# The up projection of an expert's last tile over 128 columns where only its first half is filled

## The chip, the cores and the metric

The kernel runs on one core of a Trainium2 chip. The metric is the device time in microseconds from launch to end; three runs of the kernel before gave 713.33, 713.6 and 719.42 us, with a median of 713.6 us. A core has five engines that run side by side and wait for each other by semaphores: PE (matmuls), DVE (vector), ACT (activations), POOL (GpSimd, here also the issuer of the indirect DMAs) and SP (issuer of the plain DMAs).

## The reference, cut to what matters

The program is one transformer layer over x of shape (4, 512, 256): a gated linear attention with its own dense MLP, and then a mixture of experts. Only the second part is touched. There, 2048 tokens of width D = 256 are normalised, eight experts (E = 8) get a score for each token, the two best (K = 2) are taken, and each expert's output is added with its weight:

```python
logits = xf @ gate_w + gate_b
top_val, top_idx = jax.lax.top_k(logits, K)
gate_score = jax.nn.softmax(top_val, axis=-1)
...
h = jax.nn.gelu(xf @ w1 + b1, approximate=False)
y = h @ w2 + b2
return (acc + y * w[:, None], None)
```

w1 is 256 x 1024 (the up projection) and w2 is 1024 x 256 (the down projection).

## The kernel before, in words

The first part (attention, dense MLP, routing of each batch) writes the normalised rows to DRAM and a routing table in which every expert has its tokens in columns of 128. In the expert stage, a tile is PAIR = 2 such columns, TILE = 256 tokens, of one expert. An expert gets as many tiles as its columns need, at least one (MIN_TILES), so its last tile may have only its first column filled; its second half then belongs to no token, and the scatter at the end writes nothing for it. How many tiles there are is known only on the chip: DVE counts the tokens, makes the running sum cum_f of tiles per expert and writes two versions of it into `bounds` (lines 1557 and 1558: the first tile of the next expert, and the last tile of this one, "less=1"), and into `full` a flag for each expert that is 1 where the last tile has both halves (line 1560). PE, ACT and DVE wait until the three writes are done (`bounds_ready`, 3) and then load these numbers into registers, one load for each (`first_tile`, line 384, whose load is line 389; on PE also line 954 for the flag, `both`). PE only then waits for the packed table and turns its first tile.

For each tile i the stages are: POOL gathers the tile's 256 rows (`fetch`, line 585), DVE copies them (`hand_over`, line 1579), PE transposes them in four matmuls (`turn`, line 908, matmul at line 915), ACT and DVE split the transposed tile into a high and a low part (`x_high`, `x_low`, lines 1168 and 1574), PE runs the up projection (`fc1`, line 918), ACT applies GELU and rounds (`gelu`, `hid_high`), DVE makes the low part (`hid_low`), PE runs the down projection once for each half of the tile (`fc2_half`, line 929), DVE adds the bias and weighs (`add_bias`, `weigh`, lines 1593 and 1600), and POOL adds the rows into the output with an indirect DMA (`add_rows`, line 595). A weighed tile may be written only when POOL has released its buffer (`y_free`, line 600), which it does when the scatter-add before has landed.

Each product of the two projections is three matmuls of type float32r (`product`, lines 363 to 366: high by high, high by low, low by high). In the up projection the weights are the stationary operand (128 x 128) and the 256 tokens stream: 8 blocks of the hidden width by 2 blocks of D by 3 products, 48 matmuls, the first four blocks into `up_ps`, the other four into `mix_ps`. In the down projection the tokens are stationary, and each half is 8 x 3 = 24 matmuls; the first half goes to `ring`, the second to `res_ps`.

PE's order is fixed by hand: up projection of a tile, transposes of the one after it, down projection of the tile before. Within an expert this is a loop on the chip (line 966); across a border the up projection of the new expert's first tile comes ahead of the down projection of the old expert's last (`fc2_last`, line 942). There the flag is already in use: `fc2_last` leaves the second half out where `both` is 0, with a test on PE at line 945 and one at 947. POOL's order is: first half's scatter-add, the gathers of the tile four ahead, second half's scatter-add.

```python
def fc1(before, e):
    ...
    last = product(fc1_out[f], [w[:, kb, f * P:(f + 1) * P] for w in ew1[e % 2]],
                   [z[:, kb, :] for z in xT], kb == 0, kb == KB - 1)
...
def fc2_last(i, e):
    fc2_half(i, e, 0)
    with pe.If(both[e] > 0):
        fc2_half(i, e, 1)
```

Of the kernel before, what the change touches and what calls it, by code (L numbers as in the profile page):

```python
# [8 lines left out]
I32 = mybir.dt.int32  # L9
# [9 lines left out]
def build(nc, x, Wq, Wk, Wkg1, Wkg2, bkg2, Wv, Wg, bg, Wo, ln1_w, ln2_w, W1, W3, W2,  # L19
# [40 lines left out]
    with ExitStack() as ctx:  # L60
        def sb(name, shape, dt=F32, scope=ctx):
            return scope.enter_context(nc.sbuf_tensor(name, shape, dt))
# [24 lines left out]
        b2_bc = sb("b2_bc", [P, E, D])  # L87
        bounds = sb("bounds", [P, 2, E + 1], I32)
        eps = sb("eps", [P, 1])
# [273 lines left out]
        def product(dst, a, b, start, stop, **kw):  # L363
            nc.tensor.matmul(dst, a[0], b[0], start=start, stop=False, **kw)  # L364
            nc.tensor.matmul(dst, a[0], b[1], start=False, stop=False, **kw)  # L365
            return nc.tensor.matmul(dst, a[1], b[0], start=False, stop=stop, **kw)  # L366
# [17 lines left out]
        def first_tile(eng, e, less=0):  # L384

            if e == 0:
                return 0 - less
            most = 2 * T // TILE + MIN_TILES * E
            return eng.value_load(bounds[0:1, less, e:e + 1], min_val=MIN_TILES - less, max_val=most)

# [241 lines left out]
        def _(pe):  # L632
# [284 lines left out]

            def fc1(before, e):

                pe.wait_ge(xT_lo, before + 2)  # L920
                for half in range(2):
                    late(pe, gelu_done, FB * before + FB // 2 * (1 + half))
                    for f in range(FB // 2 * half, FB // 2 * (half + 1)):
                        for kb in range(KB):
                            last = product(fc1_out[f], [w[:, kb, f * P:(f + 1) * P] for w in ew1[e % 2]],
                                           [z[:, kb, :] for z in xT], kb == 0, kb == KB - 1)
                    last.then_inc(fc1_ps, 1)

            def fc2_half(i, e, h):
# [8 lines left out]
            def fc2(i, e):  # L938
                for h in range(PAIR):
                    fc2_half(i, e, h)  # L940
# [9 lines left out]

            pe.wait_ge(bounds_ready, 3)
            starts = [first_tile(pe, e) for e in range(E)]
            lasts = [first_tile(pe, e + 1, less=1) for e in range(E)]
            both = [pe.value_load(full[0:1, e:e + 1], min_val=0, max_val=1) for e in range(E)]
            pe.wait_ge(packed, E)
            turn(0, first=True)
            for e in range(E):
                before = lasts[e - 1] if e > 0 else -1
                pe.wait_ge(ew1_split, e + 1)
                fc1(before, e)  # L960
                turn(before + 2)
                if e > 0:
                    fc2_last(before, e - 1)
                pe.wait_ge(ew2_split, e + 1)
                with pe.If(lasts[e] > starts[e]):
                    with pe.Fori(starts[e], lasts[e]) as i:
                        fc1(i, e)
                        turn(i + 2)
                        fc2(i, e)
            fc2_last(lasts[E - 1], E - 1)  # L970
# [3 lines left out]
        def _(act):  # L974
# [214 lines left out]

            act.wait_ge(bounds_ready, 3)  # L1190
            starts = [first_tile(act, e) for e in range(E)]
# [23 lines left out]
        def _(dve):  # L1215
# [341 lines left out]
            for less in range(2):  # L1557
                V.tensor_scalar(bounds[:, less, 1:E + 1], cum_f[:], float(-less), None, ALU.add).then_inc(bounds_ready, 1)
            dve.wait_ge(bounds_chain, 7)
            V.tensor_scalar(full[:], full_f[:], 0.0, None, ALU.is_equal).then_inc(bounds_ready, 1)  # L1560
            dve.wait_ge(bounds_ready, 3)

# [99 lines left out]
```

## Time and profile before

| what | value |
|---|---|
| runs | 713.33, 713.6, 719.42 us; median 713.6 us |
| the profiled execution's own time | 718.2 us |
| its span, from the first to the last instruction | 716.1 us |
| expert stage (first transposes to the end) | 435.0 to 716.1 us |
| mean granted clock of PE | 0.846 of full speed |

A profile shows one execution. Engines run side by side, so their busy times don't add up; a row that ends in "[0.78 <-PEq L949]" says how long the engine had been idle before it and what ended that. PEq, POOLq, DVEq are the sequencers of the engines, which load registers, test and wait. A matmul's row gives its start and a modelled length; since matmuls are pipelined, the distance from one start to the next is what a matmul costs in a stream.

### The profile page before, as it was taken

What the parts mean: (1) busy time and instruction counts of PE and PEld (TensorE: products, weight loads), DVE (VectorE), ACT (ScalarE), POOL (GpSimd) and SP (SyncE); (2) the same over time, 40 slices, a digit from 0 to 9 for tenths busy, and PEclk for the clock granted to TensorE, in tenths of its full rate; (3) what the DMA queues carried; (4) which work ended last, traced back from release to release, by engine and by line L of the source; (5) the groups of instructions that cost most, each with busy time, mean ns of one, the idle gap of its engine ahead of it and who ended that gap; (6) DMA issues with size and microseconds to landing.
All of it is one profiled execution on the core that took longest, in us unless ns stands there. A gap on an engine that the chain in (4) does not pass through costs nothing.

```text
span 716.1 us, 10116 instructions
## 1 busy us (share of the span) xinstructions
PE 537.7 (75%) x3266; PEld 444.9 (62%) x3266; DVE 421.0 (59%) x738; ACT 278.2 (39%) x494; POOL 298.0 (42%) x258
## 2 busy tenths in 40 slices
PE   1845777969787697887679505999999996899940
PEld 1512355745655456565368404999999996899940
DVE  4699556875678846798345423534553455757430
ACT  2621261144421435212154104555654565666430
POOL 3054214330137511276115044254656565565644
PEclk9955587988879879799679656999999999999985
DMA  6400000100110000100040413222342345454321
GB/s 209 173 0 1 0 30 30 31 0 30 59 59 1 0 29 29 59 1 1 29 146 2 143 57 103 74 44 44 93 103 46 42 99 155 140 158 96 46 40 20
DMA packets 31694, 43.43 MB, mean 61 GB/s; under 512 B 5653, under 2 KB 26154, under 8 KB 31530
## 3 DMA queue, kind: packets, MB, share of 16 engines
q1 hardware_dynamic: 22282, 32.39, 13.2%
q0 software_dynamic: 9376, 10.57, 8.5%
q8 instruction: 21, 0.34, 0.2%
q14 instruction: 15, 0.12, 0.1%
HBM read 29.90 MB, written 10.16 MB: 56 GB/s over the span
## 4 chain that ended last, share of the span: by engine, by line
issue 26%; PE 25%; DVE 16%; DMA 12%; POOL 11%; ACT 7%; POOLq 1%; DVEq 1%; SPq 1%; ACTq 0%
DMA out_dram<-y_out,row_out 11%; PE up_ps L364 4%; POOL landing L591 4%; DVE kv L1274 4%; PE up_ps L365 3%; PE up_ps L366 3%; DVE state L1277 3%; POOL qs L533 3%; POOL row_in L588 3%; PE res_ps L742 2%; PE mix_ps L800 2%; DVE prod L1311 2%; PE mix_ps L724 2%; PE ring L733 1%; ACT hT L1082 1%
## 5 line engine op out<-in xcount | busy, mean ns | idle before, releaser
L533 POOL TENSOR_TENSOR qs<-state,q_sb 128x512 f32<-128x512 f32 x64 | 86.6, 1355 | 216.0 <-DVE state L1277 213.8
L604 POOL DMA_INDIRECT out_dram<-y_out,row_out x42 | 84.5, 2012 | 41.6 <-DVE y_out L1605 33.1
L1277 DVE TENSOR_TENSOR_SCAN state<-decay,kv 128x512 f32<-128x512 f32 x64 | 93.3, 1457 | 6.7 <-DVE kv L1274 5.6
L1188 ACT CAST hidT<-hid 128x1024 fp32r<-128x1024 f32 x42 | 42.1, 1053 | 65.3 <-PE res_ps L366 60.7
L541 POOL DMA_INDIRECT routing_table<-record,where x32 | 41.0, 1281 | 49.7 <-DVE where L1408 42.8
L364 PE MATMUL up_ps<-xT,ew 128*128 128x256 f32 x168 | 50.3, 300 | 14.1 <-DVE xT L1576 13.3
L591 POOL DMA_INDIRECT landing<-normed_rows,row_in x48 | 49.6, 1033 | 25.8 <-POOL row_in L588 17.2
L1082 ACT CAST hT<-prod 128x512 fp32r<-128x512 f32 x24 | 14.9, 620 | 116.7 <-DVE prod L1311 116.7
L1590 DVE TENSOR_TENSOR hidT<-hid,hidT 128x1024 fp32r<-128x1024 f32 x42 | 49.5, 1221 | 11.5 <-ACT hidT L1188 11.5
L364 PE MATMUL ring<-ew,hidT 128*128 128x256 f32 x168 | 48.6, 289 | 2.7 <-DVE hidT L1590 2.7
L365 PE MATMUL up_ps<-xT,ew 128*128 128x256 f32 x168 | 49.3, 294 | 0.0
L366 PE MATMUL up_ps<-xT,ew 128*128 128x256 f32 x168 | 49.2, 293 | 0.0
L1274 DVE TENSOR_TENSOR kv<-ring,k_sb 128x512 f32<-128x512 f32 x64 | 43.2, 675 | 7.8 <-PE ring L710 7.2
L724 PE MATMUL mix_ps<-qs,pick 128*32 128x512 f32 x128 | 24.7, 854 | 30.3 <-POOL qs L533 28.6
L365 PE MATMUL ring<-ew,hidT 128*128 128x256 f32 x168 | 46.8, 279 | 0.0
L366 PE MATMUL ring<-ew,hidT 128*128 128x256 f32 x168 | 46.8, 279 | 0.0
L366 PE MATMUL mix_ps<-xT,ew 128*128 128x256 f32 x168 | 46.7, 278 | 0.0
L364 PE MATMUL mix_ps<-xT,ew 128*128 128x256 f32 x168 | 46.7, 278 | 0.0
L365 PE MATMUL mix_ps<-xT,ew 128*128 128x256 f32 x168 | 46.6, 277 | 0.0
L364 PE MATMUL up_ps<-zn2T,w 128*128 128x512 f32 x96 | 44.8, 467 | 1.1 <-DVE zn2T L1304 0.7
L364 PEld LDWEIGHTS up_ps<-xT,ew 128*128 128x128 f32 x168 | 34.7, 206 | 15.5 <-issue 15.5
L709 PE MATMUL ring<-vT,spread 128*128 128x512 f32 x64 | 32.7, 511 | 14.0 <-DVE kv L1274 14.0
(238 smaller groups left out, 1576.0 us busy)
## 6 DMA issues: line engine op xcount, KB each, us to landing
raw_e<-in_L_ffn_fc_w_dram SPq DMA_DIRECT2D x16, 1024.0 KB, 5.8
xin<-in_L_attn_x_dram SPq DMA_DIRECT2D x4, 512.0 KB, 3.5
y_keep<-y SPq DMA_DIRECT2D x4, 512.0 KB, 2.9
x_keep<-xin SPq DMA_DIRECT2D x4, 512.0 KB, 2.9
out_dram<-x SPq DMA_DIRECT2D x4, 512.0 KB, 2.9
normed_rows<-x SPq DMA_DIRECT2D x4, 512.0 KB, 2.9
raw<-in_L_attn_W_dram SPq DMA_DIRECT2D x2, 704.0 KB, 7.7
b_bc<-in_L_ffn_fc_b_dram SPq DMA_DIRECT2D x1, 1024.0 KB, 10.0
```

Of the source, the lines that this page charges most:

```text
L364: nc.tensor.matmul(dst, a[0], b[0], start=start, stop=False, **kw)
L365: nc.tensor.matmul(dst, a[0], b[1], start=False, stop=False, **kw)
L366: return nc.tensor.matmul(dst, a[1], b[0], start=False, stop=stop, **kw)
L533: nc.gpsimd.tensor_tensor(qs[d % QS][:], state[d % 2][:], q_sb[:], ALU.mult).then_inc(qs_ready, 1)
L541: nc.gpsimd.indirect_dma_start(out=table_dram, out_offset=bass.IndirectOffsetOnAxis(ap=where[:, k, t:t + 1], axis=0), in_=record[:, k, t, ...
L591: nc.gpsimd.indirect_dma_start(out=landing[:, h, :], out_offset=None, in_=normed_dram, in_offset=bass.IndirectOffsetOnAxis(ap=row_in[:, h: ...
L604: nc.gpsimd.indirect_dma_start(out=out_rows, out_offset=bass.IndirectOffsetOnAxis(ap=row_out[:, h:h + 1], axis=0), in_=y_out[:, h, :], in_ ...
L724: last = nc.tensor.matmul(oT_ps[m][2 * H * j:2 * H * (j + 1), :], pick[:, e, :], qs[(d - 3 + j) % QS][:], start=e == 0, stop=e == 1)
L1188: nc.scalar.copy(hidT[0][:, fs, :], hid[:, fs, :]).then_inc(hid_hi, 1)
L1274: V.tensor_tensor(kv[d % 2][:], ring[d % 2][:], k_sb[:], ALU.mult).then_inc(kv_ready, 1)
L1277: V.tensor_tensor_scan(state[d % 2][:], decay[:], kv[d % 2][:], 0.0, ALU.mult, ALU.add).then_inc(state_ready, 1)
L1590: V.tensor_tensor(hidT[1][:, fs, :], hid[:, fs, :], hidT[0][:, fs, :].bitcast(F32), ALU.subtract).then_inc(hid_lo, 1)
```

## The change

The up projection gets a width: `fc1(before, e, tokens)` streams `tokens` columns, 256 or 128. For an expert's first tile (`fc1_first`), PE tests whether the expert has more than this tile or the flag `both`, and runs all 256 columns or 128. For the last tile of an expert with several, the last iteration is taken out of the loop, and `fc1_last` tests the flag. The loop therefore ends one tile earlier, at `ends`, a third version of the bounds ("less=2"), which DVE writes with one more instruction and PE loads into eight more registers; `bounds_ready` is awaited at 4 in place of 3 by PE, ACT and DVE. GELU and all that follows still covers 256 columns.

```diff
--- before.py
+++ after.py
@@ -85,7 +85,7 @@
         cols = sb("cols", [P, NV])
         B1_C, LN1_C, LN2_C, BK_C, BG_C = 0, E * FB, E * FB + KB, E * FB + 2 * KB, E * FB + 2 * KB + 1
         b2_bc = sb("b2_bc", [P, E, D])
-        bounds = sb("bounds", [P, 2, E + 1], I32)
+        bounds = sb("bounds", [P, 3, E + 1], I32)
         eps = sb("eps", [P, 1])
         full = sb("full", [P, E], I32)
         unit = sb("unit", [P, 1])
@@ -386,7 +386,7 @@
             if e == 0:
                 return 0 - less
             most = 2 * T // TILE + MIN_TILES * E
-            return eng.value_load(bounds[0:1, less, e:e + 1], min_val=MIN_TILES - less, max_val=most)
+            return eng.value_load(bounds[0:1, less, e:e + 1], min_val=max(MIN_TILES - less, 0), max_val=most)
 
         block = ctx.enter_context(nc.Block())
 
@@ -915,16 +915,30 @@
                         last = nc.tensor.transpose(ring[0][:, c:c + P], xt[:, h, kb * P:(kb + 1) * P], ident[:])
                 last.then_inc(xT_ps, 1)
 
-            def fc1(before, e):
+            def fc1(before, e, tokens=TILE):
 
                 pe.wait_ge(xT_lo, before + 2)
                 for half in range(2):
                     late(pe, gelu_done, FB * before + FB // 2 * (1 + half))
                     for f in range(FB // 2 * half, FB // 2 * (half + 1)):
                         for kb in range(KB):
-                            last = product(fc1_out[f], [w[:, kb, f * P:(f + 1) * P] for w in ew1[e % 2]],
-                                           [z[:, kb, :] for z in xT], kb == 0, kb == KB - 1)
+                            last = product(fc1_out[f][:, 0:tokens], [w[:, kb, f * P:(f + 1) * P] for w in ew1[e % 2]],
+                                           [z[:, kb, 0:tokens] for z in xT], kb == 0, kb == KB - 1)
                     last.then_inc(fc1_ps, 1)
+
+            def fc1_first(before, e):
+
+                with pe.If(both[e] + lasts[e] > starts[e]):
+                    fc1(before, e)
+                with pe.If(both[e] + lasts[e] < starts[e] + 1):
+                    fc1(before, e, P)
+
+            def fc1_last(before, e):
+
+                with pe.If(both[e] > 0):
+                    fc1(before, e)
+                with pe.If(both[e] < 1):
+                    fc1(before, e, P)
 
             def fc2_half(i, e, h):
                 pe.wait_ge(y_summed, PAIR * i + h + 1)
@@ -948,25 +962,30 @@
                     pe.wait_ge(fc2_ps, PAIR * i + 1)
                     pe.sem_inc(fc2_ps, 1)
 
-            pe.wait_ge(bounds_ready, 3)
+            pe.wait_ge(bounds_ready, 4)
             starts = [first_tile(pe, e) for e in range(E)]
             lasts = [first_tile(pe, e + 1, less=1) for e in range(E)]
+            ends = [first_tile(pe, e + 1, less=2) for e in range(E)]
             both = [pe.value_load(full[0:1, e:e + 1], min_val=0, max_val=1) for e in range(E)]
             pe.wait_ge(packed, E)
             turn(0, first=True)
             for e in range(E):
                 before = lasts[e - 1] if e > 0 else -1
                 pe.wait_ge(ew1_split, e + 1)
-                fc1(before, e)
+                fc1_first(before, e)
                 turn(before + 2)
                 if e > 0:
                     fc2_last(before, e - 1)
                 pe.wait_ge(ew2_split, e + 1)
                 with pe.If(lasts[e] > starts[e]):
-                    with pe.Fori(starts[e], lasts[e]) as i:
-                        fc1(i, e)
-                        turn(i + 2)
-                        fc2(i, e)
+                    with pe.If(lasts[e] > starts[e] + 1):
+                        with pe.Fori(starts[e], ends[e]) as i:
+                            fc1(i, e)
+                            turn(i + 2)
+                            fc2(i, e)
+                    fc1_last(ends[e], e)
+                    turn(ends[e] + 2)
+                    fc2(ends[e], e)
             fc2_last(lasts[E - 1], E - 1)
 
 
@@ -1187,7 +1206,7 @@
                     act.wait_ge(gelu_done, FB * i + FB // 2 * (half + 1))
                     nc.scalar.copy(hidT[0][:, fs, :], hid[:, fs, :]).then_inc(hid_hi, 1)
 
-            act.wait_ge(bounds_ready, 3)
+            act.wait_ge(bounds_ready, 4)
             starts = [first_tile(act, e) for e in range(E)]
             lasts = [first_tile(act, e + 1, less=1) for e in range(E)]
             x_high(0)
@@ -1556,9 +1575,10 @@
             dve.wait_ge(bounds_chain, 6)
             for less in range(2):
                 V.tensor_scalar(bounds[:, less, 1:E + 1], cum_f[:], float(-less), None, ALU.add).then_inc(bounds_ready, 1)
+            V.tensor_scalar(bounds[:, 2, 1:E + 1], cum_f[:], -2.0, 0.0, ALU.add, ALU.max).then_inc(bounds_ready, 1)
             dve.wait_ge(bounds_chain, 7)
             V.tensor_scalar(full[:], full_f[:], 0.0, None, ALU.is_equal).then_inc(bounds_ready, 1)
-            dve.wait_ge(bounds_ready, 3)
+            dve.wait_ge(bounds_ready, 4)
 
 
             starts = [first_tile(dve, e) for e in range(E)]
```

## Rows read from the trace of the kernel before

**Rows 1.** The summary's first line: busy time, share of the span, instructions.
```profile
PE 537.7 (75%) x3266; PEld 444.9 (62%) x3266; DVE 421.0 (59%) x738; ACT 278.2 (39%) x494; POOL 298.0 (42%) x258
```

**Rows 2.** Windows: length, busy PE, PEld, DVE, ACT, POOL, clock, DMA, GB/s.
```profile
455.62:513.57 57.95, 57.95 (x503) 57.95 (x502) 25.26 (x41) 29.75 (x57) 25.98 (x27) 1.00 0.28 55
...
582.00:623.00 41.00, 30.83 (x232) 29.85 (x231) 25.20 (x31) 25.93 (x40) 23.24 (x19) 0.92 0.50 158
```

**Rows 3.** Chain of waits: 513.57 to 705 by line, and pieces (start, us, what).
```profile
by line: issue 39.6%; DMA out_dram<-y_out,row_out 33.6%; POOL landing L591 11.2%; POOL row_in L588 8.2%; DVE y_out L1605 3.0%; POOLq L621 1.0%; POOL out_dram L604 0.8%; POOLq L382 0.6%; DVEq L1605 0.6%; POOLq L588 0.5%; POOLq L604 0.5%; DVE
...
506.29 3.74 DMA out_dram<-y_out,row_out
...
554.11 4.58 DMA out_dram<-y_out,row_out
...
565.69 4.82 DMA out_dram<-y_out,row_out
```

**Rows 4.** Waits, 435 to 717: total us, times, longest us.
```profile
DVE y_out L1605 <- POOLq L600: 29.1, 14, 8.3
```

**Rows 5.** Timeline of DVE: weighing before the first and the fifth half-filled tile.
```profile
511.53 0.61 DVE L1605 TENSOR_SCALAR y_out<-y_sum,table 128x256 f32<-128x256 f32 x2
...
683.21 0.62 DVE L1605 TENSOR_SCALAR y_out<-y_sum,table 128x256 f32<-128x256 f32 x2 [1.16 <-POOLq L600]
```

**Rows 6.** Groups of instructions on PE, by form: count, busy us, mean ns, idle before.
```profile
L364 PE MATMUL up_ps<-xT,ew 128*128 128x256 f32 x168 | 50.3, 300 | 14.1 <-DVE xT L1576 13.3 <-PEq L949 0.8
...
L364 PE MATMUL res_ps<-ew,hidT 128*128 128x256 f32 x120 | 33.4, 278 | 0.0
```

**Rows 7.** Timeline of PE: an up projection's ends, the gate, a plain float32 group.
```profile
495.80 0.28 PE L364 MATMUL up_ps<-xT,ew 128*128 128x256 f32 x1
...
501.46 0.60 PE L915 MATMUL ring<-ident,xt 128*128 128x128 f32 x4
...
193.36 1.95 PE L800 MATMUL mix_ps<-gate_sb,x3T 128*128 128x8 f32 x16 [0.73 <-ACT x3T L1093]
195.17 0.67 PE L364 MATMUL up_ps<-zn2T,w 128*128 128x512 f32 x1
...
92.94 3.72 PE L742 MATMUL res_ps<-wo,ogT 128*128 128x256 f32 x16
96.31 0.58 PE L364 MATMUL up_ps<-znT,wg 128*128 128x512 f32 x1
```

**Rows 8.** Weight loads of the gate and an expert: ns min, median, max; first, last start.
```profile
L800 PEld LDWEIGHTS mix_ps<-gate_sb,x3T x64: 186/272/338, 193.4 to 410.3; 128*128 128x128 f32 x64
...
L364 PEld LDWEIGHTS res_ps<-ew,hidT x120: 187/188/192, 458.4 to 676.2; 128*128 128x128 f32 x120
```

**Rows 9.** Sequencers' register loads (lines 389 and 954): ns min, median, max; first, last start.
```profile
L389 PEldq TENSOR_LOAD <-bounds x15: 294/301/483, 417.3 to 426.6; - x15
...
L389 DVEq SEQ_ASSERT  x15: 23/23/41, 418.1 to 426.7; - x15
...
L954 PEldq SEQ_ASSERT  x8: 18/18/18, 427.8 to 432.3; - x8
```

**Rows 10.** Timeline ahead of the expert stage: the bounds, the first transposes.
```profile
416.89 0.29 DVE L1558 TENSOR_SCALAR bounds<-cum_f 128x8 int32<-128x8 f32 x2
...
435.02 1.09 PE L915 MATMUL ring<-ident,xt 128*128 128x128 f32 x4 [19.27 <-DVE xt L1584]
```

**Rows 11.** PE's tests (lines 945, 965: ns min, median, max), and the bare place.
```profile
L945 PEldq COMPARE_BRANCH  x8: 74/218/228, 514.4 to 689.3; - x8
...
L965 PEldq COMPARE_BRANCH  x8: 68/207/458, 443.3 to 685.7; - x8
...
517.43 0.36 PE L364 MATMUL up_ps<-xT,ew 128*128 128x256 f32 x1 [0.78 <-PEq L949]
```

**Rows 12.** Timeline of PE behind a long wait: the first matmul and the sixteenth.
```profile
601.49 0.55 PE L364 MATMUL up_ps<-xT,ew 128*128 128x256 f32 x1 [4.67 <-DVE xT L1576]
...
604.83 0.31 PE L364 MATMUL up_ps<-xT,ew 128*128 128x256 f32 x1
```

## The prediction

> **What bounds the kernel now.** I read the summary first: no engine is busy throughout, PE 75% of the span [rows 1]. So the stage that is changed decides, and the windows of it come second [rows 2]. From 455.62 to 513.57 PE never rests (57.95 of 57.95 us); from 582 to 623 it is busy 30.83 of 41 us. A shorter PE could therefore pay early in the stage and hardly later. The chain of waits, third, sharpens this [rows 3]. From 513.57 on, its sum by line names DMA into the output, "issue" (descriptors on POOL) and POOL's lines, and no PE line among those shown. One link repeats, here from 554.11 to 565.69, 11.6 us apart: the scatter-add lands, POOL hands the buffer back, DVE weighs the next tile, POOL fetches two gathers and issues the next scatter-add. The waits agree [rows 4]: DVE's weighing waited for POOL's release 14 times, 29.1 us in all, 2.1 us each. So a tile later on could have its products 2 us earlier or later and the chain would not notice. At the first half-filled tile it is otherwise: DVE weighed at 511.53 without waiting for POOL, behind work that PE had fed [rows 5].
>
> How many tiles are concerned: every tile issues its second half of the down projection into res_ps unless that half is empty. The up projection's first product has 168 matmuls into up_ps = 21 tiles x 4 blocks x 2; res_ps has 120 = 15 tiles x 8 [rows 6]. So 6 of 21 tiles are half filled and run narrower, each 8 x 2 x 3 = 48 matmuls.
>
> **The change part by part.**
>
> *The narrow matmuls.* The first half-filled tile's up projection starts at 495.80 and its transposes follow at 501.46: 5.66 us over 48 is 0.118 us per matmul of 256 columns [rows 7]. No row shows this operation at 128 columns. The bounds are these. If the columns set the pace, it halves with them: 0.06 us. If the weight load sets it, the nearest row is the gate: 16 float32 matmuls of only 8 columns start at 193.36 and the next group at 195.17, 0.113 us each [rows 7]. The gate's weight load takes 186 ns at least and the expert's 187 ns [rows 8], so it is the same load: 8 columns in place of 256 save 5 ns. From the other side, plain float32 at 256 columns (start 92.94, next group at 96.31, 16 matmuls) runs at 0.21 us each [rows 7]; if 128 columns of this type cost as much, a matmul loses 0.09 us. I take 0.113, because it is the row with the same load and fewer columns. The six tiles then save 6 x 48 x 0.005 = 1.4 us of PE, of which only the first tile's 0.24 us lies on a path that DVE was waiting for; the other five end in a wait for POOL. I count 0.2 us.
>
> The Trainium skill ("TensorE: Matmul & The Clock Gate", section "LDWEIGHTS (loading the stationary operand)") prices a load by the columns of the weights over 1.2 GHz and not by what streams: an estimate of 107 ns for these 128 columns, which speaks against the change. The gate's 0.113 us agrees with it. By that rule a tile's up projection would go from 5.66 to 5.1 us at best.
>
> *The new bound read by PE.* This is the part that costs. PE now loads 8 more registers (ends) before it may start the first tile. It makes 15 loads from 417.3, the last starting at 426.6: 9.3 us over 14 steps, 0.66 us each. The 8 of the flag follow, and the last one's closing assertion is at 432.3 [rows 9]. The first transposes wait for the gathered rows and start at 435.02 [rows 10], so PE has 2.6 us to spare. Eight more loads take 8 x 0.66 = 5.3 us and end at 437.6; with the 0.1 us of the extra DVE instruction (two such take 0.29 us [rows 10], overlapped) that PE now waits for, and the same 0.1 us of semaphores and issue, the transposes start near 437.9, 2.9 us late. Nothing hides that: PE's first transposes feed ACT, DVE and the first products, POOL's first scatter-add waits for the result, and the chain follows from there to the end. ACT and DVE wait for the same semaphore's higher value and lose the 0.1 us, but DVE's 15 loads end at 426.7, 8 us ahead of the first transposes [rows 9, 10], and ACT's first work there comes behind those: nothing. Bounds: 0 (if the loads run faster than now) and 3.1. I take 2.9.
>
> *The branches.* Each expert gets two tests around its first tile, one around its shorter loop, two around its last tile. A test on PE takes about 0.2 us and at most 0.46 [rows 11], so up to 2 us per expert of sequencer time. But the sequencer runs ahead: the first test behind the half-width down projection starts at 514.4, while that group of 24 matmuls, 513.57 on, streams at 0.118 us until 516.4. Two microseconds of tests hide behind queued matmuls; at the first tile of all they hide behind ACT's and DVE's split of x. The one place where they are bare is behind a half-filled tile, where PE waits for its own products and then stands 0.78 us [rows 11]. One more test there costs 0.2 us at the first half-filled tile; elsewhere PE then waits for DVE anyway. Bounds 0 and 0.46 x 6 = 2.8; I take 0.2. The peeled last iteration holds the same instructions in the same order, so nothing changes for what queues behind it.
>
> *Untouched:* GELU, casts and the split still run over all 256 columns, so ACT, DVE and POOL have the work they had.
>
> **Sum.** +2.9 (loads) +0.2 (tests) -0.2 (narrow matmuls) = +2.9 us on the profiled execution's own 718.2 us (span 716.1 and 2.1 around it): 721.1. That execution stands 4.6 us above the median of the runs, 713.6; the same +2.9 gives 716.5 there, 0.4% slower. About 1%, 7 us, can be told from no change with this kernel, whose three runs spread over 6 us.
>
> **The rivals.**
>
> *The pace follows the columns* (0.06 us). For: a matmul of 256 columns needs 5 ns more than the gate's of 8, so something in it does grow with the columns. Against: that something is 5 ns out of 118. PE saves 48 x 0.058 = 2.8 us in each of six tiles, 16.7 us in all, and the chain would swallow nearly all. At the first half-filled tile the scatter-add lands at 510.03 (506.29 + 3.74, rows 3), DVE could weigh 0.27 us later, as it does in the free-running link, and does so at 511.53: 1.2 us to win. Later tiles wait for POOL already: 0. So +2.9 + 0.2 - 1.2 = +1.9, 715.5. The Trainium skill ("TensorE: Matmul & The Clock Gate", section "Back-to-back issue gap") gives such a gap for isolated matmuls: as an estimate 56 against 109 ns, a fall by half as in this rival.
>
> *PE's clock falls during the narrow stream* (the slower side). Rows show the lower of its two levels, 1.2 in place of 2.4 GHz, after rest: behind 4.67 us of waiting, matmuls of 256 columns came 0.22 us apart for 15 steps (601.49 to 604.83), against 0.118 [rows 7, 12]; the granted share of that stretch is 0.92 [rows 2]. Such a spell loses 15 x 0.105 = 1.6 us. In the narrow stream the array is fed half as densely, without rest; no row shows what the clock does then. One or two such spells per half-filled tile cost 1.6 to 3.2 us. The first tile passes all of it on; the fifth (DVE's margin there is 1.16 us [rows 5]) passes on 0.4 to 2.0; one of the others, with the mean margin of 2.1, up to 1.1. Together 2.0 to 6.3 us on top of +2.9: 718.5 to 722.8. It becomes slower by over 1% only near its upper end.
>
> *Narrow matmuls of this type run slower* (0.21 us, the float32 row). PE loses 48 x 0.093 = 4.5 us in each half-filled tile. Against the margins that passes on 4.5 at the first, 2.4 at the second, 3.3 at the fifth; the third and fourth lie between PE's own waits (4.67 us [rows 12]) and pass on up to 2; the last has no successor. About 11 us with the loads' 2.9: 727.5. It decides as soon as the pace is above 0.16 us.
>
> *The loads cost nothing* because PE starts no later: 713.6. Only if a load took half its 0.66 us.
>
> That the change does not do what it says I leave without a chance: the flag already skips the second halves, and 120 of 168 shows that it is right six times.
>
> **How the numbers follow.** Forecast 0.62 (own range 714 to 719); columns 0.12; clock 0.15; slower matmuls 0.06; free loads 0.05. The predicted time is the forecast's, 716.5. The range goes down to 712 (the columns rival and free loads, less the spread of the runs) and up to 723.5 (the clock rival whole); it leaves out the slow matmuls and a few parts in a hundred below. Slower by over 1% means above 720.7: half of the clock rival, the slow matmuls, together 0.13. Faster by over 1%, below 706.5, has no case here; 0.02 for what I have not seen. Within 1%: 0.85.
>
> **What would show it.** Right: 23 rather than 15 loads of bounds on PE, first transposes 2.5 to 3 us later against DVE's table copies; 128-column rows, 288 in all, whose tile spans 5.2 to 5.7 us; the chain after the first half-filled tile still without PE. Wrong: an up projection of under 4 us on a half-filled tile (columns), matmuls 0.21 us apart inside one (clock, if the weight loads lengthen with them; type, if they do not), or a first transpose on time. The whole is wrong if PE enters the chain in the later part.

## The result, and the profile after

| | before | after |
|---|---|---|
| median of the runs compared | 716.39 us (713.33 to 719.42, 4 runs) | 731.09 us (727.78 to 731.37, 4 runs) |
| ratio | 1 | 1.0195, 95% interval 1.0152 to 1.0238 |
| profiled execution: time, span | 718.2, 716.1 us | 730.95, 729.0 us |

The change makes the kernel 2.0% slower. I had forecast 0.4% slower; the result lies above the range. In the profiled executions 12.9 us of span are to be found.

The profile's page of the kernel after: the summary's first line, the instruction queue (packets, MB, share of the DMA engines), and the chain that ended last.

```profile
PE 548.2 (75%) x3266; PEld 456.7 (63%) x3266; DVE 421.6 (58%) x739; ACT 278.9 (38%) x494; POOL 296.3 (41%) x258
...
q8 instruction: 33, 0.54, 0.3%
...
PE 8%; issue 3%; DMA 1%; POOL 1%; DVE 0%; ACT 0%; POOLq 0%; DVEq 0%; ACTq 0%
```

The same queue on the page of the kernel before:

```profile
q8 instruction: 21, 0.34, 0.2%
```

Against [rows 1] PE and its weight loads are busy 10.5 and 11.8 us longer with the same 3266 matmuls; DVE has one instruction more, and the others changed by less than 2 us. Program code is fetched 33 times instead of 21, some 16 KB a time (0.54 MB over 33), and 25 of the 33 pieces came within the expert stage, against 13 of 21 before. The chain that ended last, which the profile follows back to 624.5, now runs through PE; [rows 3] showed no PE line behind 513.57.

**The start of the stage.** PE's register loads (lines 389 and 969) in the kernel after: ns minimum, median, maximum; first and last start.

```profile
L389 PEldq TENSOR_LOAD <-bounds x23: 294/300/482, 417.0 to 431.5; - x23
...
L969 PEldq SEQ_ASSERT  x8: 18/18/18, 432.7 to 437.2; - x8
```

The timeline of DVE in the kernel after, the bounds:

```profile
416.54 0.29 DVE L1577 TENSOR_SCALAR bounds<-cum_f 128x8 int32<-128x8 f32 x2
```

The timeline of PE in the kernel after: first transposes, the first half-filled tile's up projection (499.54 to 504.85), the start of the next tile but one, a later half-filled one (591.47 to 601.74), and up projections that begin behind idle time (in brackets, with what ended it).

```profile
437.34 1.09 PE L915 MATMUL ring<-ident,xt 128*128 128x128 f32 x4 [21.93 <-issue]
...
499.54 0.23 PE L364 MATMUL up_ps<-xT,ew 128*128 128x128 f32 x1
...
504.85 0.62 PE L915 MATMUL ring<-ident,xt 128*128 128x128 f32 x4
...
520.52 0.36 PE L364 MATMUL up_ps<-xT,ew 128*128 128x256 f32 x1 [0.87 <-PEq L963]
...
591.47 0.45 PE L364 MATMUL up_ps<-xT,ew 128*128 128x128 f32 x1 [4.83 <-issue]
...
601.74 1.07 PE L915 MATMUL ring<-ident,xt 128*128 128x128 f32 x4
...
612.48 0.55 PE L364 MATMUL up_ps<-xT,ew 128*128 128x256 f32 x1 [5.85 <-issue]
...
652.49 0.35 PE L364 MATMUL up_ps<-xT,ew 128*128 128x256 f32 x1 [2.81 <-issue]
...
655.57 0.58 PE L365 MATMUL up_ps<-xT,ew 128*128 128x256 f32 x1 [2.72 <-issue]
```

Two tiles of before, in PE's timeline, the fourteenth and the eighteenth of the stage, that answer to the ones at 591.47 and 652.49 (the one at 612.48, the fifteenth, answers to [rows 12]):

```profile
586.27 0.36 PE L364 MATMUL up_ps<-xT,ew 128*128 128x256 f32 x1 [1.19 <-DVE xT L1576]
...
639.74 0.28 PE L364 MATMUL up_ps<-xT,ew 128*128 128x256 f32 x1
```

How to read the loss: the way from the bounds to the first transposes is 437.34 - 416.54 = 20.80 us, against 435.02 - 416.89 = 18.13 [rows 10]: +2.7. The stage behind it, from the first transposes to the end of the span, takes 729.0 - 437.34 = 291.7 us against 716.1 - 435.02 = 281.1: +10.6. The bounds themselves came 0.4 us earlier, which leaves 12.9. At 520.52 the stage is still only 0.8 us behind beyond the loads (520.52 - 517.43 - 2.3). At 591.47 it is 2.9 behind beyond them, at 612.48 8.7, at 652.49 10.4. So the large part is lost from 586 on: where PE stands idle by "issue", waiting for nothing that the profile names, and in the tile behind such an idle time, which lasts 10.27 us (591.47 to 601.74).

Groups of PE's instructions, by form, in the kernel after: count, busy us, mean ns, idle before, and what ended it.

```profile
L364 PE MATMUL up_ps<-xT,ew 128*128 128x256 f32 x120 | 37.7, 314 | 15.1 <-issue 10.2 <-DVE xT L1596 4.0 <-PEq L963 0.9
L365 PE MATMUL up_ps<-xT,ew 128*128 128x256 f32 x120 | 37.2, 310 | 2.7 <-issue 2.7
...
L364 PE MATMUL up_ps<-xT,ew 128*128 128x128 f32 x48 | 14.1, 294 | 4.8 <-issue 4.8
```

Together 22.6 us of idle before up projections, 17.7 of it by "issue"; before it was 14.1, none of it "issue" [rows 6]. What PE's sequencer did meanwhile stands in its tests: the one for a second tile (line 980), the one inside it (981), and one of each pair around the first and the last tile (933, 940), ns minimum, median, maximum.

```profile
L980 PEldq COMPARE_BRANCH  x8: 68/1856/5037, 446.2 to 701.0; - x8
...
L981 PEldq COMPARE_BRANCH  x4: 65/74/712, 446.4 to 667.5; - x4
...
L933 PEldq COMPARE_BRANCH  x8: 77/234/361, 445.6 to 690.6; - x8
...
L940 PEldq COMPARE_BRANCH  x4: 74/79/420, 497.9 to 679.3; - x4
```

All but one group are cheap, as in [rows 11]. The test for a second tile, at most 458 ns before, now has a median of 1856 ns, which among eight is the mean of the fourth and the fifth: four are short, and four, at the experts that have one tile only, are long (3.6, 5.0, 4.1 and 3.7 us in the trace, from 586.8 on). These four jump over all that stands inside: in before a loop body of 100 matmuls (48 up, 4 transposes, 2 x 24 down), now that body and a peeled tile with both widths written out, 48 x 2 + 4 + 48 = 148 more.

The Trainium skill ("Runtime: NRT & Kernel Launch", section "Instruction fetch mechanics") says that an engine's program comes in by 16 KiB blocks, in sequence, and that a branch taken to a place outside the held pages has to fetch that page before work goes on. The 16 KB pieces of the instruction queue and the four long tests agree with that.

### The profile page after: what moved, and what is told of

The parts are those of the page before. It is cut to its first block and busy times, and to the rows that moved or that the text cites. A ratio compares the mean times of both kernels' runs of the same rounds, so it can differ in the third digit from the quotient of the medians.

```text
span 729.0 us, 10174 instructions
## 1 busy us (share of the span) xinstructions
PE 548.2 (75%) x3266; PEld 456.7 (63%) x3266; DVE 421.6 (58%) x739; ACT 278.9 (38%) x494; POOL 296.3 (41%) x258
## 3 DMA queue, kind: packets, MB, share of 16 engines
q1 hardware_dynamic: 22282, 32.39, 13.1%
## 5 line engine op out<-in xcount | busy, mean ns | idle before, releaser
L604 POOL DMA_INDIRECT out_dram<-y_out,row_out x42 | 81.8, 1947 | 50.8 <-DVE y_out L1625 42.3
L364 PE MATMUL up_ps<-xT,ew 128*128 128x256 f32 (+1 forms) x168 | 51.8, 308 | 19.9 <-issue 15.0
L364 PE MATMUL ring<-ew,hidT 128*128 128x256 f32 x168 | 50.4, 300 | 4.2 <-DVE hidT L1610 4.2
L365 PE MATMUL up_ps<-xT,ew 128*128 128x256 f32 (+1 forms) x168 | 51.5, 307 | 2.7 <-issue 2.7
L366 PE MATMUL up_ps<-xT,ew 128*128 128x256 f32 (+1 forms) x168 | 51.3, 305 | 0.0
L364 PEld LDWEIGHTS up_ps<-xT,ew 128*128 128x128 f32 x168 | 36.6, 218 | 21.4 <-issue 19.6
L365 PE MATMUL ring<-ew,hidT 128*128 128x256 f32 x168 | 48.5, 289 | 0.0
L366 PE MATMUL ring<-ew,hidT 128*128 128x256 f32 x168 | 48.4, 288 | 0.0
L364 PE MATMUL mix_ps<-xT,ew 128*128 128x256 f32 (+1 forms) x168 | 48.0, 286 | 0.0
L366 PE MATMUL mix_ps<-xT,ew 128*128 128x256 f32 (+1 forms) x168 | 47.9, 285 | 0.0
L365 PE MATMUL mix_ps<-xT,ew 128*128 128x256 f32 (+1 forms) x168 | 47.9, 285 | 0.0
L1596 DVE TENSOR_TENSOR xT<-ring,xT 128x512 fp32r<-128x512 f32 x22 | 15.2, 691 | 55.8 <-ACT xT L1189 55.8
L1198 ACT ACTIVATE hid<-up_ps,cols 128x256 f32<-128x256 f32 x84 | 33.0, 475 | 33.7 <-PE up_ps L366 18.3
```

What stands on the lines that cost most here:

```text
L604: nc.gpsimd.indirect_dma_start(out=out_rows, out_offset=bass.IndirectOffsetOnAxis(ap=row_out[:, h:h + 1], axis=0), in_=y_out[:, h, :], in_ ...
L1198: nc.scalar.activation(hid[:, f, :], fc1_out[f], ACT.Gelu, bias=cols[:, B1_C + e * FB + f:B1_C + e * FB + f + 1]).then_inc(gelu_done, 1)
```

## The experiments

The theory after the first look, here the jump theory: the loss in the stage is the stall of a jump over much code, and the narrow matmuls give nothing. Rivals: the narrow width costs time by the clock; the extra register loads cost more than 2.7 us; a longer program is slower as such. (Letters in the expectations hold for the one they stand in.) For each kernel: the code that a one-tile expert jumps over (in matmuls), the longest such test, the fetches of code, PE's idle before up projections, the stage as above (one execution each), and the ratio to before.

| kernel | jumped over | longest test, us | fetches | idle, us | stage, us | ratio (95%) |
|---|---|---|---|---|---|---|
| before | 100 | 0.46 | 21 | 14.1 | 281.1 | 1 |
| e9_pad_end | 100 | 0.45 | 23 | 11.6 | 283.9 | 1.0007 (0.9974 to 1.0040) |
| e8_more_loads | 100 | 0.46 | 21 | 13.8 | 282.5 | 1.0065 (1.0033 to 1.0096) |
| e3_first_only | 100 | 0.43 | 25 | 12.3 | 283.6 | 1.0044 (1.0011 to 1.0076) |
| e6_pad_48 | 148 | 1.51 | 25 | 13.1 | 280.8 | 1.0014 (0.9980 to 1.0049) |
| e7_in_loop | 148 | 1.28 | 28 | 19.4 | 284.3 | 1.0046 (1.0012 to 1.0080) |
| e10_pad_96 | 196 | 3.56 | 28 | 15.6 | 284.2 | 0.9984 (0.9945 to 1.0023) |
| e11_pad_144 | 244 | 5.23 | 31 | 29.1 | 299.5 | 1.0205 (1.0132 to 1.0278) |
| e2_late_loads | 248 | 5.33 | 33 | 22.2 | 289.5 | 1.0134 (1.0061 to 1.0206) |
| after | 248 | 5.04 | 33 | 22.6 | 291.7 | 1.0195 (1.0152 to 1.0238) |
| e1_full_width | 248 | 7.21 | 33 | 24.9 | 291.6 | 1.0195 (1.0122 to 1.0268) |
| e4_two_hops | 248, in two | 4.80 | 34 | 22.2 | 292.1 | 1.0204 (1.0130 to 1.0279) |
| e5_pad_192 | 292 | 6.12 | 33 | 28.5 | 298.6 | 1.0221 (1.0168 to 1.0273) |

In e9_pad_end nothing inside the stage differs from before, and its stage is 2.8 us longer: differences of 3 us in that column say nothing.

**e1_full_width**: the change with the full width in both arms.

```diff
                 with pe.If(both[e] + lasts[e] < starts[e] + 1):
-                    fc1(before, e, P)
+                    fc1(before, e)
...
                 with pe.If(both[e] < 1):
-                    fc1(before, e, P)
+                    fc1(before, e)
```

> As the change, but both arms of each test run the up projection over all 256 columns: same code length, tests and loads, no narrow matmul. Theory 'jump' (PE stands 3.6 to 5.0 us in the taken test that jumps over the whole code for further tiles, for each of the four experts with one tile): those tests stay at 3 to 5 us, time within 3 us of the changed kernel, some 728 to 732. Rival 'width' (the narrow stream costs the time, above all the one that ran 10.3 us at the lower clock): time falls to 720 or less, and the tests do not matter.

Measured: 730.84 us, the ratio of the changed kernel to the digit, with intervals of 0.4 and 0.7% to each side. The narrow columns bring nothing and cost nothing that can be seen at the end: the rival of the width falls as a cause of the 2%. The clock does show a difference at the place behind the stall. Windows of the kernel after (length, busy time of each engine, granted clock, DMA share, GB/s): the first half-filled tile, the one at 591.47, and the fifth.

```profile
499.54:504.85 5.31, 5.31 (x50) 5.31 (x49) 3.65 (x6) 3.49 (x6) 1.54 (x3) 1.00 0.20 28
591.47:601.74 10.27, 10.27 (x49) 10.27 (x49) 3.54 (x5) 3.47 (x5) 5.63 (x5) 0.50 0.32 66
680.87:686.19 5.32, 5.32 (x51) 5.32 (x49) 3.74 (x6) 3.50 (x6) 1.93 (x2) 1.00 0.32 42
```

The window of the full-width kernel that answers to the middle one:

```profile
592.99:600.93 7.94, 7.94 (x48) 7.94 (x49) 2.96 (x4) 3.47 (x5) 4.01 (x4) 0.69 0.33 62
```

Behind a stall of 4.83 us (5.16 there), the narrow stream stayed at the lower level, 1.2 GHz, for all its 48 matmuls, 0.214 us each; the wide one came back during its 48, in 7.94 us. The five other narrow streams of the changed kernel, with no idle time ahead, kept the full clock, at 5.31 us each.

**e2_late_loads**: the change with the new bound loaded expert by expert, behind the expert's first up projection.

```diff
-            ends = [first_tile(pe, e + 1, less=2) for e in range(E)]
...
                 fc1_first(before, e)
+                end = first_tile(pe, e + 1, less=2)
                 turn(before + 2)
...
```

> As the change, but PE loads each expert's new bound inside the expert's code, behind its first up projection, in place of all eight ahead of the first tile. All theories: first transposes start again near 435 (2.3 us earlier than in the changed kernel). If the shift passes through to the end, the time falls by 2 to 2.5 us, to about 729. If the later stalls swallow it, it stays at 731.

Measured: 726.48 us, 1.0134. The timeline of PE in it:

```profile
436.52 1.09 PE L915 MATMUL ring<-ident,xt 128*128 128x128 f32 x4 [19.42 <-DVE xt L1604]
```

The first transposes wait for the gathered rows again, as in [rows 10], and come 18.28 us behind the bounds (418.24), as before. The time falls by 4.6 us against the changed kernel, twice the 2 to 2.5 expected, though the intervals of the two ratios overlap; 1.3% stays. The loads explain about a third of the loss and not the rest.

**e8_more_loads**: the kernel before with eight more loads on PE.

```diff
             lasts = [first_tile(pe, e + 1, less=1) for e in range(E)]
+            again = [first_tile(pe, e + 1, less=1) for e in range(E)]
```

> The kernel before with eight more register loads on PE ahead of the first tile (the last-tile bounds a second time). Theory 'late start': the first transposes start 2.3 us later against DVE's bounds, as in the changed kernel, and the end moves by as much, 2 to 2.5 us. If the later waits for POOL swallow it, the time is that of the kernel before.

Measured: 722.46 us, +0.65%, or 2.4 to 6.9 us, where 2 to 2.5 was expected. The timeline of PE in it:

```profile
435.91 1.09 PE L915 MATMUL ring<-ident,xt 128*128 128x128 f32 x4 [21.93 <-issue]
```

This is 20.79 us behind its bounds (415.12): +2.7 as in the changed kernel, with 23 loads and "issue" as the releaser in both. The loads alone delay the first transposes as the forecast said, and the time by that or somewhat more.

**e3_first_only**: the narrow arm for an expert's first tile alone, with the loop as before (shown against before).

```diff
-                fc1(before, e)
+                fc1_first(before, e)
```

> One part alone: only an expert's first tile is tested and narrow, the loop is as before and there is no new bound; the code that a one-tile expert jumps over is as long as before (100 matmuls). 'Jump': that test falls back to below 0.5 us, the time to 713 to 719. 'Width': the narrow stream of the fourth half-filled tile still runs at a lower clock or the like, and the time stays above 722.

Measured: 720.78 us, 1.0044; the test for a second tile in it:

```profile
L980 PEldq COMPARE_BRANCH  x8: 68/208/433, 446.5 to 690.8; - x8
```

The jump passes over 100 matmuls, as before, and takes what it took before. What this kernel adds without the longer jump costs 0.1 to 0.8%; the time lies between the two that were expected. The second sign of the rival "width" did appear: the fourth half-filled tile ran at a lower clock. Its window, and that of the same tile in the kernel before:

```profile
589.67:598.54 8.87, 8.87 (x48) 8.87 (x49) 2.98 (x4) 5.64 (x7) 5.17 (x5) 0.59 0.71 179
...
586.27:591.79 5.52, 5.52 (x48) 5.49 (x48) 2.69 (x4) 3.38 (x4) 4.05 (x5) 1.00 0.80 240
```

The narrow stream began behind 1.74 us of waiting for x, its first matmuls came 0.11 us apart, and from 591.3 on they came 0.21 apart, at the lower level. Two wide streams of this kernel, behind 1.48 and 1.81 us of idle time, kept the full clock; a wide one of e6_pad_48 behind 1.93 us lost it for a time and was done in 7.26 us, at a granted clock of 0.76. At this tile it is 3.4 us, and 0.44% of the time is 3.2; whether the one makes the other was not tried with full width in this kernel.

**e4_two_hops**: the change with the loop's test and the peeled tile's test one behind the other, so that a one-tile expert makes two shorter jumps.

```diff
-                with pe.If(lasts[e] > starts[e]):
-                    with pe.If(lasts[e] > starts[e] + 1):
-                        with pe.Fori(starts[e], ends[e]) as i:
...
+                with pe.If(lasts[e] > starts[e] + 1):
+                    with pe.Fori(starts[e], ends[e]) as i:
...
+                with pe.If(lasts[e] > starts[e]):
                     fc1_last(ends[e], e)
```

> As the change, with one edit: the test around the loop and the test around the peeled last tile stand one behind the other in place of one inside the other, so that a one-tile expert takes two jumps, over 100 and 148 matmuls, in place of one over 248. 'Jump' by length of one jump: both tests below 1 us, and the time falls to about 719 (the late start of 2.3 us stays). If what counts is the code passed over in all, the two together still take 3 to 5 us, and the time stays at 728 or more.

Measured: 731.89 us, 1.0204. The two tests in it, first and second hop:

```profile
L980 PEldq COMPARE_BRANCH  x8: 68/342/553, 447.6 to 702.5; - x8
...
L985 PEldq COMPARE_BRANCH  x8: 68/1672/4797, 499.2 to 702.9; - x8
```

The jump theory in its first form, that the length of one jump decides, fell here: the first hop over 100 is cheap, the second over 148 stalls up to 4.8 us, although 148 in one jump take 1.5 at most (e6_pad_48). The code passed over in short succession comes nearer, but does not decide alone either, as the next kernels show.

**e6_pad_48, e10_pad_96, e11_pad_144, e5_pad_192**: the kernel before with idle matmuls, behind a test that never holds, inside the body that a one-tile expert skips; range(1), (2), (3) and (4) put in 48, 96, 144 and 192.

```diff
                 with pe.If(lasts[e] > starts[e]):
+                    with pe.If(lasts[e] > starts[e] + 12):
+                        for again in range(1):
+                            fc1(starts[e], e)
                     with pe.Fori(starts[e], lasts[e]) as i:
```

> As the run with 192 idle matmuls, with 48: the jump of a one-tile expert passes over 148 matmuls in place of 100. 'Code passed over', if it grows with length: tests of 0.5 to 2.5 us, time 0 to 6 us above the kernel before. If there is a step between 100 and 148, the tests take 3 us or more and the time rises by 8 or more.

> The kernel before with 96 idle matmuls in the skipped body of the second-tile test, so that a one-tile expert's jump passes over 196 matmuls: between 148 (1.3 to 1.5 us at most, time about that of before) and 248 (3.6 to 5.0 us, plus 14 us). If the stall grows with the code passed over: tests of 1.5 to 4 us at the one-tile experts and a time 4 to 12 us above before, ratio 1.005 to 1.017. If there is a step between 148 and 248 with nothing in between: either as at 148 (under 1.5 us, ratio under 1.005) or as at 248 (3.5 us or more each, ratio 1.015 or more).

> The kernel before with 144 idle matmuls in the skipped body of the second-tile test: a one-tile expert's jump passes over 244 matmuls, as in the changed kernel (248), with nothing else of the change. Theory A (the length passed over decides; at 196 the stalls were up to 3.6 us and cost no time, at 248 up to 5.0): tests of 3.5 to 6 us at the one-tile experts, PE in the chain of waits, a time 7 to 12 us above before, ratio 1.010 to 1.016, which is what the changed kernel keeps without the late loads (1.013). Theory B (the rest of the change's cost comes from its narrow matmuls or its tests, not from the jump): tests as long, but a ratio under 1.005.

> The kernel before, with nothing but idle code added: at the head of the code for an expert's further tiles stands a block of 192 matmuls behind a test that is never true (no expert has more than 12 further tiles). A one-tile expert then jumps over 292 matmuls in place of 100; the work is the same. Theory 'code passed over' (PE waits in the jump until the instructions behind it are fetched): the test at that place takes 3 to 6 us for the four one-tile experts, also the inner jump over 192 may take 1 to 3 us for the other four; time 10 to 18 us above the kernel before, PE idle for 'issue' before the next up projection. Rival (the stall needs the changed order or the new tests): tests below 0.6 us and the time of the kernel before.

Measured: 719.86, 719.33, 735.9 and 734.46 us. The tests of the kernel with 96, the outer one and the inner one, which experts of several tiles take:

```profile
L965 PEldq COMPARE_BRANCH  x8: 68/262/3562, 443.1 to 688.4; - x8
...
L966 PEldq COMPARE_BRANCH  x4: 336/350/452, 443.3 to 652.2; - x4
```

and of the kernel with 144:

```profile
L965 PEldq COMPARE_BRANCH  x8: 68/1712/5227, 440.9 to 704.0; - x8
...
L966 PEldq COMPARE_BRANCH  x4: 340/3186/5867, 441.0 to 664.8; - x4
```

Both run the instructions of before and one test more for an expert of several tiles. Between 196 and 244 the median of the outer test goes from 262 to 1712 ns, as in the changed kernel, and the time from none to 2.05%, above the 1.0 to 1.6% expected. So the jump alone, without narrow matmuls, peeled loop or loads, makes a loss of this size. The jump is shown as a cause that suffices, though not in its exact size, since in the 144 and 192 kernels the experts of several tiles stall too (line 966, up to 5.9 and 6.0 us, where 1 to 3 was expected for 192), which they don't in the changed one. These inner stalls also show that the length is not all: the inner jump over 144 took 5.87 us at 441.0, behind straight code, while the outer one over 148 takes 1.5 at most; and of the four one-tile experts' jumps over 196 one took 3.56 us, the others 0.45 to 1.06. Where in the 16 KB pieces a jump starts and lands may matter too; no run varied that by itself. My expectation for 96 named 4 to 12 us in the case that the stall grows with the code; the longest test did grow (1.5, 3.6, 5.2, 6.1 us), the time did not. At 196 three stalls fell on up projections, 7.9 us in all, but mostly where PE waited for x anyway: its idle before up projections rose by 1.5 us only, from 14.1 to 15.6.

**e7_in_loop**: both widths for every tile inside the old loop, without the new bound and the peeled tile; the jump passes over 148 (shown against the kernel after).

```diff
-            def fc1_last(before, e):
+            def fc1_next(i, e):
...
-                with pe.If(both[e] > 0):
-                    fc1(before, e)
-                with pe.If(both[e] < 1):
-                    fc1(before, e, P)
+                with pe.If(both[e] + lasts[e] > i + 1):
+                    fc1(i, e)
+                with pe.If(both[e] + lasts[e] < i + 2):
+                    fc1(i, e, P)
...
+                    with pe.Fori(starts[e], lasts[e]) as i:
+                        fc1_next(i, e)
+                        turn(i + 2)
+                        fc2(i, e)
```

> The whole change with less code: the last tile stays in the loop, whose body tests whether this is the last iteration and the flag is 0, and runs 256 or 128 columns; no new bound is loaded. A one-tile expert jumps over 148 matmuls. 'Code passed over': about the time of the run with 48 idle matmuls, 0 to 6 us above the kernel before, clearly below the changed kernel's. If the narrow streams or the tests cost something of their own, it stays at 726 or more.

Measured: 719.86 us, 1.0046. This does all that the change is for, on all six tiles, and is not faster than before: the long tests are gone (up to 1.28 us), and no gain appears beneath them. Not all stalls are gone: of its 19.4 us of idle before up projections 13.5 end by "issue", two pieces of them, 3.95 and 2.75 us, between neighbouring matmuls of one up projection, where no test stands.

**e9_pad_end**: the kernel before with 1536 matmuls behind one test that never holds, at the end of PE's program.

```diff
             fc2_last(lasts[E - 1], E - 1)
+            with pe.If(lasts[E - 1] > starts[E - 1] + 12):
+                for e in range(E):
+                    for again in range(4):
+                        fc1(starts[e], e)
```

> The kernel before with 1536 more matmuls written behind one test that never holds, at the very end of PE's program, past the last output row. Nothing else differs, and nothing on the way jumps over them but that one test, after the work. Theory A (a stall comes only where a jump on the way passes over much code): the time is that of before, 713 to 724 us, ratio within 0.5% of 1, and the tests inside the loop stay under 0.5 us. Theory B (a longer program is slower as such, wherever the code lies): slower by 1% or more. The last test also tells how a jump goes: if all that lies between is fetched on the way, it lasts over 12 us; if only the place that it goes to is fetched, 2 to 6 us.

Measured: 719.91 us, 1.0007 (0.9974 to 1.0040): a longer program costs nothing that shows where no jump on the way passes over it, and that rival falls as a cause of the 2%. The test itself:

```profile
L971 PEldq COMPARE_BRANCH  x1: 4262/4262/4262, 694.7 to 694.7; - x1
```

It passes over 1536 matmuls in 4.3 us, no more than others over 248, and the instruction queue counts 23 fetches, two more than before: the place that is jumped to is fetched, not what lies between.

## Why the prediction was wrong

**The step that failed** is "A test on PE takes about 0.2 us and at most 0.46 [rows 11]", counted with bounds of 0 and 2.8 us in all. The stage lost 10.6 us in the profiled execution. I took the duration as a property of the test. The 458 ns of [rows 11] belonged to a jump over 100 matmuls of code, and the change puts 148 more behind the same test. The row was read, and what lay behind the jump was not counted. With it failed "The peeled last iteration holds the same instructions in the same order, so nothing changes for what queues behind it": true of the instructions that run, not of the code that is passed over. The hint in the profile was the instruction queue (21 fetches of code, 13 of them within the stage): the program does not lie on the chip as a whole. By e2_late_loads the jump and what goes with it are worth 0.6 to 2.1%; by e3_first_only and e7_in_loop 0.1 to 0.8% stay when the jump is short, so I estimate the long jump itself at about 0.9% of the 1.34% (1.34 - 0.45), with intervals nearly as wide; e7_in_loop keeps some stalls, so its 0.46% is not free of them.

**How the stall becomes time.** Idle before up projections rises by 8.5 us (14.1 to 22.6). At 612.48 most of the 5.85 us only replaces the 4.67 of [rows 12]; at 591.47 4.83 stand in place of 1.19, at 652.49 and 655.57 2.81 and 2.72 in place of none. The one at 655.57 is not the length of a test: it stands between two neighbouring matmuls behind the jump, and in the trace a further piece of code was fetched at 652.9. The tile at 591.47 then takes 10.27 us, at the lower clock, where before took 5.52: 4.8 more. Of these 13.3 us the stage shows 10.6. (The tiles at 612.48 and 652.49 had a granted clock of 0.64 and 0.68 as well, against 0.77 and 1.00 before; what of all this reaches the end was not split up.) The chain of waits of the kernel after, from 640 to 660, has stalls as links:

```profile
649.68 2.81 issue
...
652.85 2.72 issue
```

So "the whole is wrong if PE enters the chain in the later part", as the forecast put it, came true.

**The register loads**: right. Forecast +2.9 with transposes near 437.9; the way from bounds to transposes grew by 2.7, transposes at 437.34, and the loads alone cost 2.4 to 6.9 us by time, an interval that holds 2.9.

**The narrow matmuls**: right. Forecast 0.113 us each because the weight load sets the pace; 5.31 us over 48 is 0.111 at the full clock. The rival "the pace follows the columns" is out, and in e1_full_width nothing of the gain can be seen at the end.

**The rival of the clock** was half right. In the changed kernel five of the six narrow streams ran at a granted clock of 1.00; at the one behind the stall matmuls came 0.21 us apart, the forecast's sign for this rival, and the narrow stream kept the lower level for 48 steps, where I had put 15 from [rows 12]. In the median this is not visible, since e1_full_width has the same time. In e3_first_only the clock did fall within a narrow stream, behind 1.74 us of waiting and no stall, and cost that tile 3.4 us. So the fall that the rival feared occurs, at one tile; it is not what made the 2%.

**The rivals "slower matmuls" and "free loads"**: neither was seen; the matmuls 0.21 us apart go with the lower clock, and five tiles show 0.111.

**Open**: what the 0.45% of e3_first_only and e7_in_loop are. Both intervals exclude zero, but only just, their first transposes are on time, and their stage lengths lie inside the 3 us by which single executions differ. Candidates that the traces show are the lower clock at the fourth half-filled tile (in e7_in_loop its 48 matmuls were busy for 9.36 us, against 5.52 before) and, in e7_in_loop, the stalls that are left; neither was isolated. Also open is why the longest of the changed kernel's stalls was longer than the others. It fell together with the transfers of weights, by the windows of the kernel after:

```profile
604.00:606.80 2.80, 2.63 (x19) 2.43 (x18) 0.82 (x2) 0.02 (x1) 1.95 (x2) 0.82 1.09 374
606.80:609.00 2.20, 0.00 (x0) 0.00 (x0) 1.71 (x3) 2.17 (x3) 1.66 (x2) 1.00 1.00 386
609.00:612.40 3.40, 0.00 (x0) 0.00 (x0) 2.17 (x5) 3.35 (x2) 0.18 (x1) 0.92 0.17 57
```

The jump began at 606.8; until 609 the DMA engines were full at 386 GB/s with an expert's weights, and the transfer of the piece of code began at 609.45. In the four long tests this transfer began 1.0, 2.6, 1.8 and 1.0 us after the test, and the test ended 2.3 to 2.7 us after that; so what differs is mostly the wait for the transfer. The longest test of all, 7.21 us in e1_full_width, waited 4.85 us for its piece, with the DMA engines busy for 0.96 of that time. That the fetch waits behind such transfers is likely, and wasn't tried by moving the transfers.

## What to carry to other kernels

Code that is not run is not free: before a body is peeled or doubled inside a branch, count what the jump past it will pass over on the critical engine, and compare that with the jumps whose duration the trace shows (here the jumps of the one-tile experts: 100 matmuls 0.46 us, 148 up to 1.5, 196 up to 3.6, 244 to 292 up to 5 to 7). Such a list is no rule for another place in the code, since an inner jump over 144 took up to 5.9. A stall of that kind costs time only where the engine had no wait to hide it in, so set it beside the idle time at the same place; and fewer columns gain next to nothing where the weight load sets the matmul's pace (0.111 against 0.118 us here), which a group of matmuls with very few columns shows.

## What the hardware showed unasked

- The longest jumps on PE over 244 to 292 matmuls of code took 5.0 to 7.2 us in one go, and one over 1536 took 4.3: beyond some length, the distance no longer counts. Two jumps of 100 and 148 close behind each other stalled like one of 248; a single inner jump over 144 took up to 5.9 in one kernel, one over 148 no more than 1.5 in another.
- Idle matmuls that are never run made the kernel 2% slower by their place alone: 144 inside the jump cost 2.05%, 1536 at the program's end 0.07%, within its interval of zero.
- After a stall of about 5 us, a stream of 48 matmuls of 128 columns stayed at 1.2 GHz to its end (10.27 us), while 48 of 256 columns were done in 7.94, back at the full clock on the way. With no idle time ahead both widths kept the full clock; behind 1.74 us of waiting one narrow stream lost it on the way (8.87 us, e3_first_only), where wide ones behind 1.2 to 1.8 us at that part of the stage kept it and one behind 1.93 came back on the way (7.26 us, e6_pad_48).
